# Normalisation statistics moved into the loops of products before them, and half of the edge ordering's destination one-hots moved from VectorE to ScalarE

**Profiler page.** The page is one execution under the profiler, slowest core; times in us unless marked ns, Lnnn a source line. Parts: engine busy times, 40 slices in busy tenths (PEclk is TensorE's granted clock), DMA queues, the critical chain, the costliest instruction groups (busy, mean ns, idle before and its releaser), DMA issues.

```text
span 4503.0 us, 49069 instructions
## 1 busy us (share of the span) xinstructions
PE 3412.2 (76%) x15904; PEld 1968.6 (44%) x15904; DVE 2211.6 (49%) x3760; ACT 1264.9 (28%) x2625; POOL 1542.5 (34%) x1424
## 2 busy tenths in 40 slices
PE   2856987698854979779987967777853799659994
PEld 1533543354433645545544522223531455336662
DVE  6399988733456344244430055553444212436663
ACT  1301865311110012413211200005121331327772
POOL 1078004477775037775015167770010000020002
PEclk9955995598866989969988999998876898869997
DMA  2000001111110010001026377770021000036664
GB/s 71 5 2 1 1 1 64 67 23 22 22 22 12 28 50 20 20 20 38 29 66 215 130 212 205 205 196 29 19 104 56 5 29 5 0 93 221 222 219 152
DMA packets 179579, 326.35 MB, mean 72 GB/s; under 512 B 44986, under 2 KB 65454, under 8 KB 179042
## 3 DMA queue, kind: packets, MB, share of 16 engines
q1 hardware_dynamic: 95250, 175.93, 11.6%
q0 software_dynamic: 69152, 119.03, 10.3%
q10 hardware_dynamic: 15024, 29.40, 1.8%
HBM read 265.31 MB, written 58.52 MB: 72 GB/s over the span
## 4 chain that ended last, share of the span: by engine, by line
PE 57%; DVE 14%; DMA 9%; POOL 6%; issue 5%; ACT 5%; SPq 2%; DVEq 2%; ACTq 1%; POOLq 0%; PEldq 0%; PEld 0%
PE ps L329 24%; PE ps L338 9%; PE ps L1320 5%; PE ps L2535 4%; PE ps L1445 4%; DMA gathered<-rel_table,index_stage 4%; DMA rel_table<-rel_out 4%; POOL pair_hot L1190 2%; PE ps L2038 2%; PE ps L1380 2%; PE ps L2258 1%; PE ps L325 1%; DVE stats L551 1%; POOL kind_hot L1193 1%; DVE weights_split L148 1%
## 5 line engine op out<-in xcount | busy, mean ns | idle before, releaser
L329 PE MATMUL ps<-weights_split,xT 128*125 128x512 f16 (+1 forms) x3240 | 715.0, 382 | 49.3 <-ACT rel_out L2051 34.1
L329 PEld LDWEIGHTS ps<-weights_split,xT 128*125 128x125 f16 x3240 | 442.8, 140 | 309.9 <-issue 45.6
L771 POOL DMA_INDIRECT edge_table<-record_stage,slot_stage x320 | 403.1, 1260 | 121.9 <-issue 86.3
L2038 PE MATMUL ps<-gathered,weighted_hot 128*125 128x512 f32 x672 | 329.7, 615 | 123.3 <-DMA gathered<-rel_table,index_stage 114.4
L1986 POOL DMA_INDIRECT gathered<-rel_table,index_stage x336 | 327.3, 974 | 207.9 <-DVE index_stage L1995 141.7
L979 POOL DMA_INDIRECT count_stage<-count_table,row_stage x336 | 339.5, 1010 | 126.5 <-issue 92.8
L148 DVE TENSOR_TENSOR weights_split<-weights_in,weights_split 128x2048 f16<-128x2048 f32 (+1 forms) x55 | 123.1, 2250 | 332.4 <-ACT weights_split L135 332.4
L338 PE MATMUL ps<-xT,weights_split 128*128 128x417 f16 (+1 forms) x1296 | 242.7, 351 | 26.8 <-DVEq L268 12.7
L2038 PEld LDWEIGHTS ps<-gathered,weighted_hot 128*125 128x125 f32 x672 | 113.6, 188 | 339.1 <-DVE weighted_hot L2003 164.1
L1320 PE MATMUL ps<-chunk_hot,lane_field 125*128 125x416 f16 x1280 | 229.1, 342 | 18.4 <-DVE lane_field L1292 18.4
L2443 POOL DMA_INDIRECT rel_table<-xn,place x20 | 23.8, 1192 | 618.4 <-SPq L268 612.6
(11 more groups left out here) (508 smaller groups left out, 5868.7 us busy)
## 6 DMA issues: line engine op xcount, KB each, us to landing
weights_in<-in_L_ffn_we SPq DMA_DIRECT2D x68, 1024.0 KB, 5.6
rel_table<-rel_out ACTq DMA_DIRECT2D x80, 250.0 KB
weight_sums<-weight_rows SPq DMA_DIRECT2D x10, 1220.7 KB
weight_parts<-weight_sums POOLq DMA_DIRECT2D x10, 1220.7 KB, 22.8
weights_in<-in_L_ffn_W SPq DMA_DIRECT2D x18, 512.0 KB, 4.6
group_rows<-rel_table SPq DMA_DIRECT2D x17, 512.0 KB, 6.1
pick_table<-group_out ACTq DMA_DIRECT2D x17, 512.0 KB, 5.3
weights_in<-in_L_ffn_experts SPq DMA_DIRECT2D x8, 1024.0 KB, 5.5
```

What stands on the lines that cost most here:

```text
L329: last = pe.matmul(dst, srcT[:, a, k, tile_of(t)], w[:, b, k, :], start=start, stop=stop and k == k_blocks - 1 and a == 1)
L771: pool.indirect_dma_start(edge_table, bass.IndirectOffsetOnAxis(ap=slot_stage[:, b, j:j + 1], axis=0), record_stage[:, b, j, :], None).the ...
L2038: last = pe.matmul(bank(s), hot[:, s, j, :], got[:, s, j, :], start=j == 0, stop=j == GJ - 1)
```

**Old kernel.**

| what | value |
|---|---|
| time, median of 3 runs | 4499.75 us (4499.28 to 4503.4) |
| profiled execution, its own time | 4504.71 us |
| its span | 4503.0 us |
| busy: TensorE, VectorE, ScalarE, GpSimd | 76%, 49%, 28%, 34% |
| chain that ended last: TensorE, VectorE, DMA, GpSimd | 57%, 14%, 9%, 6% |
| the stretch of the ordering's 40 steps | 258 to 409 us |
| `dense` with four blocks of inputs: TensorE per tile | 0.36 + 2.73 us |
| `dense` with two blocks of inputs (shared expert): TensorE per tile | 0.36 + 1.44 us |
| residual loop of layer 2's expert network: VectorE per tile on the chain | 0.61 + 1.04 us |
| `bn_stats` of one tile, median | 676 ns |

**Reference program.**

```python
def _layernorm(x, axis=-1, eps=1e-05):
    m = jnp.mean(x, axis=axis, keepdims=True)
    v = jnp.var(x, axis=axis, keepdims=True)
    return (x - m) / jnp.sqrt(v + eps)
...
    xn = _layernorm(x, axis=-1)
    x = x + _L0_gnn_ref(xn, ...) + _L0_mix_ref(xn[None], ...)[0]
    x = x + _L0_ffn_ref(_layernorm(x, axis=-1)[None], ...)[0]
    xn = _layernorm(x, axis=-1)
    x = x + _L1_gnn_ref(xn, edge_index, ...) + _L1_mix_ref(xn[None], ...)[0]
    x = x + _L1_ffn_ref(_layernorm(x, axis=-1)[None], ...)[0]
    ...
```

```python
    seg = edge_type * N + dst
    agg = jax.ops.segment_sum(msg, seg, num_segments=R * N).reshape(R, N, d_out)
    cnt = jax.ops.segment_sum(jnp.ones((msg.shape[0],), dtype=x.dtype), seg, num_segments=R * N).reshape(R, N, 1)
    cnt = jnp.maximum(cnt, 1.0)
    out = out + jnp.sum(agg / cnt, axis=0)
```

**Patch.** The statistics of seven normalisations are taken tile by tile, on VectorE, directly behind the addition that completes a tile, in the stage before; the normalisation then begins with the aggregates. In the edge ordering VectorE makes the first four of the eight destination one-hots of a step, reading the row of numbers from PSUM instead of SBUF, and ScalarE makes the other four as Relu(1 - (n - d)^2), four squares and one Relu a step.

```diff
@@ layernorm_T
-        def layernorm_T(src, dst, dstT, eps=1e-5, scale=None, bias=None, tokens=None, extra=None, row_squares=None):
+        def layernorm_T(src, dst, dstT, eps=1e-5, scale=None, bias=None, tokens=None, extra=None, row_squares=None,
+                        stats_done=False):
...
-                        for t in range(NT):
-                            last = dve.bn_stats(stats[:, t, :], src[:, t, :])
-                        link(last)
+                        if not stats_done:
+                            for t in range(NT):
+                                last = dve.bn_stats(stats[:, t, :], src[:, t, :])
+                            link(last)
@@ dense
-        def dense(srcT, n, dst, k_blocks=KD, row=None, add=None, scale=None, add2=None):
+        def dense(srcT, n, dst, k_blocks=KD, row=None, add=None, scale=None, add2=None, with_stats=False):
 
             def evac(eng, u, b, link):
+                last = update(eng, u, b, link)
+                if not with_stats:
+                    return last
+                link(last)
+                return eng.bn_stats(stats[:, u, :], dst[:, u, :])
+
+            def update(eng, u, b, link):
                 if add is None:
@@ edge ordering
+                squares = sbuf(c2, "dst_distance", [TP, 2, Q // 2, TP])
+                minus_d = sbuf(c2, "minus_d_one", [TP, EC])
...
                             dve.tensor_tensor(
-                                dst_hot[:, i % 2], iota_one[0:TP].rearrange("p (o n) -> p o n", o=1).to_broadcast([TP, Q, TP]),
-                                d_one[:].rearrange("p (q i) -> p q i", q=Q)[:, :, i:i + 1].to_broadcast([TP, Q, TP]),
+                                dst_hot[:, i % 2, 0:Q // 2],
+                                ps[0:TP, 6, 0:TP].rearrange("p (o n) -> p o n", o=1).to_broadcast([TP, Q // 2, TP]),
+                                d_one[:].rearrange("p (q i) -> p q i", q=Q)[:, 0:Q // 2, i:i + 1].to_broadcast([TP, Q // 2, TP]),
                                 ALU.is_equal).then_inc(dst_ready, 1)
+                        dve.tensor_scalar(minus_d[:], d_one[:], -1.0, None, ALU.mult).then_inc(minus_ready, 1)
+                        dve.wait_ge(iota_in, 1)
...
+                    @block.scalar
+                    def _(act):
+                        act.activation(ps[0:TP, 6, 0:TP], iota_one[0:TP], ACT.Copy).then_inc(iota_in, 1)
+                        act.wait_ge(minus_ready, 1)
+                        for i in range(STEPS):
+                            b = i % 2
+                            for q in range(Q // 2):
+                                col = (Q // 2 + q) * STEPS + i
+                                last = act.activation(squares[:, b, q], iota_one[0:TP], ACT.Square, bias=minus_d[:, col:col + 1])
+                            last.then_inc(squared, 1)
+                            act.wait_ge(squared, i + 1)
+                            if i >= 2:
+                                act.wait_ge(step_done, i - 1)
+                            act.activation(dst_hot[:, b, Q // 2:Q], squares[:, b], ACT.Relu, bias=ones[0:TP, 0:1],
+                                           scale=-1.0).then_inc(dst_half_ready, 1)
...
                             pe.wait_ge(dst_ready, i + 1)
+                            pe.wait_ge(dst_half_ready, i + 1)
@@ expert_products (layer 0, last expert)
                                     evac(eng, t, u, SLOTS * i + j, i, stored).then_inc(banks_free, 1)
+                                    if x_stats and not more and j == SLOTS - 1:
+                                        eng.wait_ge(banks_free, per * i + u + 5)
+                                        eng.bn_stats(stats[:, t, :], x[:, t, :])
@@ calls
-            layernorm_T(x, xn, xT, tokens=xs)
+            layernorm_T(x, xn, xT, tokens=xs, stats_done=True)
...
-            dense(aT, first["L1_proj"], x, row="L1_mix_b", add=x)
+            dense(aT, first["L1_proj"], x, row="L1_mix_b", add=x, with_stats=True)
...
-            dense(hT, n, x, k_blocks=2, row="L1_bs2", add=x, scale=0.5)
+            dense(hT, n, x, k_blocks=2, row="L1_bs2", add=x, scale=0.5, with_stats=True)
...
-            dense(yT, first["L2_out"], x, row="L2_out_b", add=x, add2=xn)
+            dense(yT, first["L2_out"], x, row="L2_out_b", add=x, add2=xn, with_stats=True)
...
-            dense(yT, first["L3_proj"], y, row="L3_proj_b", add=v)
+            dense(yT, first["L3_proj"], y, row="L3_proj_b", add=v, with_stats=True)
...
-            dense(hT, first["L3_mlp2"], x, row="L3_mlp_b2", add=x, add2=y)
+            dense(hT, first["L3_mlp2"], x, row="L3_mlp_b2", add=x, add2=y, with_stats=True)
@@ residual of layer 2's expert network
-                return dve.tensor_tensor(res[:, t, :], res[:, t, :], b2_all[:], ALU.add)
+                link(dve.tensor_tensor(res[:, t, :], res[:, t, :], b2_all[:], ALU.add))
+                return dve.bn_stats(stats[:, t, :], res[:, t, :])
...
-                    for t in range(NT):
-                        last = dve.bn_stats(stats[:, t, :], res[:, t, :])
-                    link(last)
```

More of the change, by code:

```diff
@@ L1180, in step_cols @@
                     return t[:].rearrange("p (q i) n -> p q i n", q=Q)[:, :, i, :]
-                with Stage("pool_hot", "dst_ready", "rank_ready", "product_taken", "step_done", "dve_chain", "counts_ready") as (
-                        block, pool_hot, dst_ready, rank_ready, product_taken, step_done, dve_chain, counts_ready):
+                with Stage("pool_hot", "iota_in", "minus_ready", "squared", "dst_half_ready", "dst_ready", "rank_ready", "product_taken", "step_done", "dve_chain", "counts_ready") as (
+                        block, pool_hot, iota_in, minus_ready, squared, dst_half_ready, dst_ready, rank_ready, product_taken, step_done, dve_chain, counts_ready):
                     @block.gpsimd
@@ L1584, in _, with expert_products @@
                                           .to_broadcast([TP, NT, NE]), ALU.mult)
-                def expert_products(n0, W, evac_on, evac, store=None, extra=None):
+                def expert_products(n0, W, evac_on, evac, store=None, extra=None, x_stats=False):
                     turns, per = NE // SLOTS, NT * SLOTS
@@ L1670, in add_expert @@
                         op0=ALU.mult, op1=ALU.add)
-                expert_products(first["L0_exp"], I["L0_ffn_experts"], "vector", add_expert)
+                expert_products(first["L0_exp"], I["L0_ffn_experts"], "vector", add_expert, x_stats=True)
             with ExitStack() as c:
@@ L1928, in experts @@
             ring.issued = ring.high = ring.low = ring.used = n0 + NE
-        layernorm_T(x, xn, xT)
+        layernorm_T(x, xn, xT, stats_done=True)
         with ExitStack() as c:
@@ L2353, in build @@
             transposes(q3, yT, KD)
-            dense(yT, first["L3_proj"], y, row="L3_proj_b", add=v)
-            layernorm_T(y, v, yT, 1e-3, COL0["L3_n2_g"], COL0["L3_n2_b"])
+            dense(yT, first["L3_proj"], y, row="L3_proj_b", add=v, with_stats=True)
+            layernorm_T(y, v, yT, 1e-3, COL0["L3_n2_g"], COL0["L3_n2_b"], stats_done=True)
             pr, dst, src_of = feat_units(first["L3_mlp1"], hT, yT, KD)
```

**Outcome.** The edit saved 1.3% of the run time.

| | before | after |
|---|---|---|
| time, median of 4 runs each | 4501.57 us | 4442.56 us (4437.68 to 4447.86) |
| ratio, 95% interval | | 0.9865 (0.9845 to 0.9884) |
| profiled execution, its own time | 4504.71 us | 4437.68 us |
| its span | 4503.0 us | 4435.9 us |

The kernel became 59 us faster (4501.57 - 4442.56); the forecast was 4447 us.

What follows compares the result with a forecast made beforehand. VectorE was to set the edge-ordering step, and TensorE to hide the moved statistics at five normalisations. The terms: 4499.75 - 30 - 26 + 1.5 + 2 = 4447 us, expected between 4434 and 4464.

Steps and rivals of the forecast that it cites:

- GpSimd's work is lengthened by VectorE's: Edge ordering: 0.9 us of each later pair_hot is waiting while VectorE's f16 dst_hot holds a path both engines use.
- VectorE would set the step: Edge ordering after the change: VectorE 2.95 us a step against GpSimd's 2.8, 30 us less over 40 steps.
- ScalarE's share: Edge ordering: four squares and one Relu on ScalarE take some 2.3 us a step.
- 5.3 us at each of five normalisations: L1_proj, shared expert, L2_out, L3_proj, L3 MLP: statistics hide under TensorE except one of 0.7 us; 26 us in all.
- no gain at two places: Ahead of layer 1's first aggregation a 9.19 us weight transfer ends last; in the residual loop the statistics only move.
- some 1 us of waits: Added for waits beside the residual loop, whose statistics only move on VectorE; the forecast sum has +1.5 us.
- weights that land late: Elsewhere in the kernel, late weights may take back 2 us of the gain.
- tied to f16: Edge ordering: the prediction named VectorE's f16 dst_hot as what holds the path shared with GpSimd.

**Why the prediction held, and which term was mis-sized.**

The main cause of the 59 us is the edge ordering, 40 equal steps in which GpSimd and VectorE make the one-hots: with its two changes alone the kernel took 4469.19 us against 4500.55, 31 us less, and a step fell from 3.69 to 2.93 us. Two things did that: GpSimd's pair_hot is no longer held off by VectorE's dst_hot (1.55 us where it was 2.48 on average), and half of VectorE's dst_hot went to ScalarE, which had no work in this stage. The moved statistics alone took 4476.98 us, 24 less.

- The prediction read the ordering as a stretch in which GpSimd's work is lengthened by VectorE's: the first pair_hot took 1.55 us, the others 2.48 on average, and it forecast 1.55 for all once VectorE reads its row of numbers from PSUM. That held: 1.55 in each of the 40. With VectorE's half read from SBUF instead, its instruction stayed at a median of 0.679 us, but pair_hot went to 1.98 and the kernel to 4456.24 us, 14 more; with all eight one-hots made by VectorE from PSUM pair_hot stayed at 1.55. So the place of VectorE's input decides whether pair_hot is held off, and where both inputs are in SBUF, the rest of VectorE's instruction decides for how long: before the change a pair_hot that started with 1.09 us of dst_hot left grew by 0.95, with the half from SBUF one that started with 0.58 left grew by 0.43. In the first step of the kernel before the order is the other way round, and dst_hot, started 0.1 us behind pair_hot, took 2.50 us instead of 1.43. These rows agree with what the Trainium skill states on the page "SBUF — State Buffer", section "Who interferes with whom": a VectorE instruction with two inputs in SBUF contends with a GpSimd instruction that reads SBUF, and the order of issue decides which of the two waits.
- It forecast that VectorE would set the step, 2.95 us (its terms, 0.67, 1.12 and 1.14, add up to 2.93). Measured 2.93. On the chain of a step stand VectorE's four instructions, 2.23 us, and TensorE's last sum of 0.61, whose end frees the buffer of the next one-hots: the loop closes over both engines. A fifth VectorE instruction runs beside that sum, so VectorE is nearly full as well, and the sum of its lengths came to the same. Neither edit alone would have done it: from PSUM but all by VectorE the step is 3.43, half by ScalarE but from SBUF 3.21.
- It put ScalarE's share at some 2.3 us a step; the four squares of 0.384 us overlap and take 1.25 together, the Relu 0.711, so 1.96 in all. ScalarE waits for TensorE in 36 of the 40 steps, so this estimate decided nothing.
- It forecast 5.3 us at each of five normalisations, the statistics hidden under TensorE's products. Measured between the same instructions of the two traces: 5.91, 5.17, 5.44, 5.16 and 5.17 us. The products kept their pace beside the additional 0.694 us of VectorE a tile: 0.36 + 2.73 us in the long ones, 0.36 + 1.44 in the short one.
- It forecast no gain at two places. In front of layer 1's aggregation the weight transfer, 9.26 us, still ended last, and the stretch gave 0.12 us. The residual loop of layer 2's expert network lost 1.75 us, and the last expert of layer 0, which was not priced by itself, 0.72; the forecast spoke of some 1 us of waits and put 1.5 into its sum.
- The term that was not borne out is the one for weights that land late and take back 2 us. No transfer stands on the chain in the five stretches. What does take the statistics' place there is a table load of ScalarE of 1.28 us, for the root, that the ten bn_stats had covered; beside VectorE's aggregates it costs 0.2 us at four of the five places. The Trainium skill's page "ScalarE: Activation LUTs", section "What ACT_TABLE_LOAD costs", gives about 1283 ns for such a load, as the trace has it. Away from these stretches the term is open: in layer 3's experts two more waits for weights, 7.20 and 7.25 us, came onto the chain, and the stretch grew from 443.0 to 444.9 us; but it took 444.8 us with all eight one-hots made by VectorE from PSUM, where the chain has no additional wait for weights.
- The 2 us that are not seen and the further 1 us at the other two places cancel in part, which is luck in the size of the sum: the statistics were to save 22.5 us (26 - 1.5 - 2), and alone they saved 23.6.

Over the whole kernel the medians fell by 59.0 us, the forecast was 4499.75 - 4447 = 53; the stretches that were touched give 54.6. What the remaining 4 us are is not settled; they are within the interval of the measured gain, 52 to 70 us.

**What to carry to other kernels.**

When one engine's instruction is much shorter the first time than later, here 1.55 us against 2.48, look whether another engine's instruction with both inputs in SBUF runs beside the later ones. Moving one of those inputs to PSUM ended the holding-off here, and making that instruction shorter only lessened it; but when both engines are full, as here, the one that is freed soon waits for the other, and in kernels with moved statistics the PSUM row alone was worth 11 us, the halving alone 21, both 34. Moving a block of per-tile statistics into the stage before paid here where that stage was bound by TensorE and no transfer ended last behind it, 5.2 to 5.9 us a block, and not at the other two places; the chain showed both beforehand. When such a block goes, look at what it covered.

**What the runs showed of the hardware.**

The loop that makes the residual of layer 2's expert network shows the same holding-off with f32 data, which the prediction had tied to f16. Its lines, 3305 to 3332.3 us of the kernel after (busy us, mean ns, idle before):

```profile
L2240 POOL TENSOR_TENSOR x<-x,lnb_all 125x512 f32<-125x512 f32 x10 | 14.1, 1440 | 325.3 <-ACTq L268 325.3
L2233 DVE TENSOR_TENSOR res<-res,b_all 125x512 f32<-125x512 f32 x10 | 10.0, 996 | 0.3
...
L2234 DVE BATCH_NORM_STATS2 stats<-res 125x6 f32<-125x512 f32 x10 | 6.9, 694 | 0.3
L2232 DVE TENSOR_TENSOR res<-ps,xn 125x512 f32<-125x512 f32 x10 | 6.8, 676 | 3.2 <-PE ps L329 3.2
```

The same loop on the chain, a tile beside GpSimd's additions and one behind them:

```profile
3313.85 0.60 DVE res L2232
3314.47 1.56 DVE res L2233
...
3316.06 0.69 DVE stats L2234
...
3321.69 0.60 DVE res L2232
3322.31 0.70 DVE res L2233
```

Three VectorE instructions of like size run beside GpSimd's additions. The one with both inputs in SBUF takes 1.56 us there and 0.70 once they are over; the one with an input in PSUM and the bn_stats, which has a single input, keep 0.68 and 0.69. GpSimd's additions take 1.26 us undisturbed and up to 1.72 beside that instruction.

Before the change the lengthened ones took 1.04 us. The starts in the traces show why they are longer now: before, such an instruction started at 3371.37, when 0.49 us of a GpSimd addition were left (3370.15 to 3371.86), and grew by 0.34; with a bn_stats in between one started at 3311.57, when 1.00 us of an addition were left (3311.31 to 3312.57), and grew by 0.86. Over the ten tiles these instructions take 10.0 us where they took 9.3, which is 0.7 of the 1.75 us that the loop lost; no run parts the rest.
